# A two-layer transformer block: unread products on the array while ScalarE passes over attention 1, and all five queues in a new order

## The chip, the cores and the metric

One core of one Trainium2 chip runs the whole kernel. The metric is the time of one execution on the device in microseconds (us), as the median of several runs. The engines are TensorE (PE in the profile: matrix products, with its weight loads as PEld), VectorE (DVE), ScalarE (ACT), GpSimd (POOL), and the DMA queue that SyncE issues (SP). Each works through its own instructions in order and waits on semaphores.

## The reference, cut to what matters

The input is 32 sequences of 256 tokens with 128 features. Each goes through four residual blocks, each behind a LayerNorm:

```
x = x + attention0(norm(x))   # 16 heads of 8, causal softmax, projection, biases
x = x + experts(norm(x))      # 8 dense experts silu(x Wg) * (x Wu) @ Wd, weighed by a routing of their own
x = x + attention1(norm(x))   # 16 heads of 8, no softmax, see below
x = x + ffn(norm(x))          # 4-bit block-quantised gate, up and down products

# attention 1, for each head
s = 16 / sqrt(8) * q @ k.T - slope * |distance|, later keys -> -10000
s = s / (|s| + 1)
p = ((s + 1) / 2) ** 2
out = (p / (p.sum() + 1e-6)) @ v
```

## The kernel before, in words

The sequences are pipelined in software. One pass of the main loop, called a body here, works on several sequences at different blocks: with body number i, `a0 = i` is in attention 0, `nx = i+1` has its score maxima taken for attention 0, `nn = i+2` gets queries and keys of attention 0, `f0 = i-1` is in the experts, `a1 = i-2` is in attention 1, `t1 = i-3` finishes attention 1 and begins the last block, and `f1 = i-4` ends it. There are 39 bodies; the ones in the middle, in which every block has a sequence, form a loop on the chip.

The order of work is written out by hand, once for each of the five queues, as a function `body` of nothing but calls such as `scores1(a1, par, 3)`. Each call waits on its semaphores and issues its few instructions. An engine never skips a call that waits.

The scores of a block are made in 8 pairs of heads. TensorE writes a pair into one of the two PSUM buffers `sc0` and `sc1`, 768 columns over 128 partitions.

- Attention 0: `scores0` (TensorE, lines 537 to 543) writes `sc1`, `exp_pair` (ScalarE, 847) reads it. The next pair waits for that pass. Between them TensorE has other products: `ups` and `gates` and `downs` of the experts (637, 627, 647), `make_qk`, `make_v`, `values`, `turn_...` (transposes), `project`.
- Attention 1: `scores1` writes `sc0` and `sc1` in turn. ScalarE passes over each pair four times: `a1_abs` (854), `a1_rcp`, which is a logarithm (860) and an exponential (862), and, after VectorE's product `g_pair` (1178), `square` (867). GpSimd masks the pair (`prob_pair`, 1499), and `values` (581) reads it. `scores1(p)` waits for `g_pair(p-2)`. The ring `rcp` has two buffers.
- At the end of a body TensorE turns the quantised hidden values of the last block (`f1_turn`, 672, two halves; ScalarE copies each out at 898 and 899 in `f1_copy_hT`) and the score maxima (`turn_max`, 520; ScalarE's `copy_max`), makes `values("a1", a1, 1)`, `f1_gate` (654) and `f1_project` (679), and then the first half of the experts' gates, `gates(a0, 0)` (627). That one waits for `g_pair(a1, 6)`, and `gates(f0, 1)` at the start of the next body for `g_pair(a1, 7)`, since both write into the score buffers. `f1_up` (660) is behind it.
- `copy_out`, `copy_onT` and `copy_xT` are ScalarE's copies out of PSUM that the projection and the next block's input wait for. `route` makes the routing's logits, `route_exp` (884) reads them. GpSimd's `add_bias` (1485) waits for `residual` of attention 0 (VectorE, 1205), and `apply_norm` and `prob_pair` are queued behind it.

## Time and profile before

| what | value |
|---|---|
| median of 3 runs | 1925.53 us (1925.25 to 1926.58) |
| the profiled execution | 1928.93 us |
| its span, first to last instruction | 1927.2 us |
| mean granted TensorE clock | 0.785 of 2.4 GHz |

The span is 1.7 us less than its execution's own time, and that execution is 3.4 us longer than the median. In the windows below, the granted clock is 1.00 for 2.4 GHz and 0.50 for 1.2 GHz. Busy time of matmuls overlaps its successor's start, so TensorE shows as busy wherever products follow each other without a wait.

### The profile page before, as it was taken

What the parts mean: (1) busy time and instruction counts of PE and PEld (TensorE: products, weight loads), DVE (VectorE), ACT (ScalarE), POOL (GpSimd) and SP (SyncE); (2) the same over time, 40 slices, a digit from 0 to 9 for tenths busy, and PEclk for the clock granted to TensorE, in tenths of its full rate; (3) what the DMA queues carried; (4) which work ended last, traced back from release to release, by engine and by line L of the source; (5) the groups of instructions that cost most, each with busy time, mean ns of one, the idle gap of its engine ahead of it and who ended that gap; (6) DMA issues with size and microseconds to landing.
All of it is one profiled execution on the core that took longest, in us unless ns stands there. A gap on an engine that the chain in (4) does not pass through costs nothing. (4 is left out here: it accounts for less than half of the span.)

```text
span 1927.2 us, 42365 instructions
## 1 busy us (share of the span) xinstructions
PE 1566.5 (81%) x13837; PEld 1048.5 (54%) x13837; DVE 1397.5 (73%) x3592; ACT 1392.5 (72%) x2061; POOL 808.9 (42%) x1029
## 2 busy tenths in 40 slices
PE   1577888888888989888888998888889898887544
PEld 0255556555556666555556665555566665554322
DVE  6355677777877877777877777778778777776544
ACT  3236777788777777887777777887777778777662
POOL 3033345444444445445444454444444454344311
PEclk9977788777778887777788877777788877787766
DMA  3122222222122212212222221221222222211100
GB/s 90 42 70 75 75 66 69 67 64 69 52 76 77 75 63 66 66 63 58 71 76 77 68 67 65 65 69 52 76 77 75 62 66 68 62 39 38 50 28 9
DMA packets 106569, 122.44 MB, mean 64 GB/s; under 512 B 20420, under 2 KB 89700, under 8 KB 102408
## 3 DMA queue, kind: packets, MB, share of 16 engines
q1 hardware_dynamic: 106504, 121.62, 20.6%
q8 instruction: 35, 0.57, 0.1%
q14 instruction: 30, 0.25, 0.0%
HBM read 90.79 MB, written 29.62 MB: 62 GB/s over the span
## 5 line engine op out<-in xcount | busy, mean ns | idle before, releaser
L847 ACT ACTIVATE work<-sc 128x768 f32<-128x768 f32 x256 | 208.0, 812 | 212.0 <-PE sc L543 212.0
L1178 DVE SCALAR_TENSOR_TENSOR work<-sc,work 128x768 f32<-128x768 f32 x256 | 241.8, 954 | 136.0 <-ACT work L862 105.7
L1147 DVE TENSOR_REDUCE mx<-max_scores 128x6 f32<-128x768 f32 x256 | 243.9, 953 | 86.6 <-PE max_scores L511 85.0
L1521 POOL TENSOR_TENSOR work<-work,wts_all 128x512 f32<-128x512 f32 x128 | 220.0, 1738 | 203.5 <-DVE work L1270 202.0
L581 PE MATMUL ot<-work,V_a 128*32 128x256 f32 (+1 forms) x4096 | 256.1, 381 | 35.2 <-POOL work L1499 34.7
L1499 POOL TENSOR_SCALAR_AFFINE_SELECT work<-work 128x512 f32<-128x512 f32 x256 | 162.9, 642 | 280.1 <-ACT work L867 279.7
L854 ACT ACTIVATE work<-sc,mhalf 128x768 f32<-128x768 f32 x256 | 227.9, 890 | 43.7 <-PE sc L543 42.5
L862 ACT ACTIVATE work<-work 128x768 f32<-128x768 f32 x256 | 215.7, 843 | 8.2
L860 ACT ACTIVATE work<-work 128x768 f32<-128x768 f32 x256 | 215.8, 843 | 3.1
L867 ACT ACTIVATE work<-work 128x768 f32<-128x768 f32 x256 | 213.7, 836 | 0.0
L581 PEld LDWEIGHTS ot<-work,V_a 128*32 128x32 f32 x4096 | 123.2, 122 | 145.6 <-issue 111.6
L540 PE MATMUL sc<-QS_a,KS_a 64*128 64x256 bf16 x1024 | 158.9, 313 | 50.9 <-DVE work L1178 33.6
L1485 POOL TENSOR_TENSOR xb<-x_in,bo 128x256 f32<-128x256 f32 x32 | 25.8, 807 | 296.8 <-DVE x_a L1205 296.8
L505 PE MATMUL max_scores<-causal,identb 64*128 64x256 bf16 (+1 forms) x512 | 112.6, 311 | 35.1 <-DVE mx L1147 33.1
L1469 POOL TENSOR_SCALAR veps<-mv 128x2 f32<-128x2 f32 x128 | 46.0, 360 | 223.8 <-DVE mv L1109 216.0
L647 PE MATMUL sc<-Wd,work 128*128 128x128 f32 x1024 | 139.2, 284 | 0.7 <-DVE work L1270 0.7
L637 PE MATMUL sc<-xT,Wu 128*128 128x256 f32 x512 | 137.9, 392 | 0.7 <-DVE work L1270 0.6
L1476 POOL TENSOR_SCALAR xh<-x_a,mv,rstd 128x128 f32<-128x128 f32 x128 | 126.6, 995 | 15.8 <-POOL rstd L1471 15.8
L647 PEld LDWEIGHTS sc<-Wd,work 128*128 128x128 f32 x1024 | 121.4, 191 | 15.5 <-issue 14.6
L543 PE MATMUL sc<-QS_a,KS_a 64*128 64x128 bf16 x1024 | 128.7, 247 | 0.0
L627 PE MATMUL sc<-xT,Wg 128*128 128x256 f32 x512 | 123.0, 395 | 3.4 <-DVE work L1178 3.4
L505 PE MATMUL max_scores<-causal_x,identb_x 64*128 64x256 bf16 (+1 forms) x512 | 110.8, 311 | 0.0
(193 smaller groups left out, 3626.2 us busy)
## 6 DMA issues: line engine op xcount, KB each, us to landing
wts_all<-wts_dram SPq DMA_DIRECT2D x32, 1024.0 KB, 4.9
parts_a<-qkp_a SPq DMA_DIRECT2D x128, 192.0 KB, 2.1
QS_a<-parts_a SPq DMA_DIRECT2D x128, 96.0 KB
KS_a<-parts_a SPq DMA_DIRECT2D x128, 96.0 KB
QS_a<-parts_a SPq DMA_DIRECT2D x128, 64.0 KB
KS_a<-parts_a SPq DMA_DIRECT2D x128, 64.0 KB
x_in<-in_x SPq DMA_DIRECT2D x32, 128.0 KB, 2.2
QS_a<-parts_a SPq DMA_DIRECT2D x128, 32.0 KB
```

What stands on the lines that cost most here:

```text
L505: mm(diag, eye[rows[j], :], tri_[rows[j], None, k0:P].to_broadcast([HALF, 2, P - k0]), start=low, stop=False, skip_group_check=True, tile_ ...
L581: last = mm(o[:, 0:cols], V[a][:, t, h, :], src, start=g % 2 == 0 and t == 0, stop=g % 2 == 1 and t == 1, tile_position=(0, c), skip_group ...
L647: last = mm(SC[0][:, t, 0:D], hg[:, e, t * P:(t + 1) * P], Wd[:, e, :], start=e == 0, stop=e == E - 1)
L847: A(PT["a0"][p % RING0][:], SC[1][:, :, 0:BLK], ACT.Exp, scale=DH ** -0.5).then_inc(at["a0", "p_exp"], 1)
L854: A(r, SC[(p + 1) % 2][:, :, 0:BLK], ACT.Abs, bias=mhalf[:, 0:1]).then_inc(s_abs, 1)
L860: A(r, r, ACT.Ln, bias=1.0).then_inc(s_log, 1)
L862: A(r, r, ACT.Exp, scale=-1.0).then_inc(s_rcp, 1)
L867: A(z, z, ACT.Square).then_inc(s_gg, 1)
L1147: V_.tensor_reduce(mx3[:, 2 * p:2 * p + 2, :], MX[:, :, 0:BLK].rearrange("p j (b k) -> p j b k", k=P), AX.X, ALU.max).then_inc(s_max_read, 1)
L1178: V_.scalar_tensor_tensor(PT["a1"][p % RING1][:], SC[(p + 1) % 2][:, :, 0:BLK], 0.5, rcp[p % RRING][:], ALU.max, ALU.mult).then_inc(s_g, 1)
L1499: return G.affine_select(out=z, in_=z, compare_op=ALU.is_ge, fill=fill, base=0, pattern=[[0, 2], [0, 2], [1, P]], channel_multiplier=-1)
L1521: G.tensor_tensor(z, z, wts_all[:, :, 2 * u:2 * u + 2].rearrange("p t e -> p e t"), ALU.mult).then_inc(s_weighed, 1)
```

## The change

It adds two functions on TensorE. `keep_streaming(n, k)` waits until `on_ready` of attention 0 has been given for sequence n, and issues k products of a 128 x 128 bf16 identity with 256 columns of itself into the right half of the PSUM tile `ot`; `start=False` adds to what is there. `stream_early(n, k)` waits for `x_ready[3]` and writes such products into the left half of `mm_b`. Nobody reads either result. Every call has k = 3. A full body has 24 calls of `keep_streaming` and 5 of `stream_early`: one after `gates(f0, 1)` at the start, the other 28 between `scores1(a1, par, 0)` and `gates(a0, 0)`. The unused function `warm` goes.

And it orders all five queues anew. No instruction of the computation is added or dropped. Among the moves: TensorE turns the input of attention 1 ahead of `gates(f0, 1)`, and puts `make_qk` of attention 0 ahead of `scores0(1)` and `make_v` of attention 1 behind it; ScalarE takes `a1_rcp(6)` ahead of `route_weights`, and has `a1_rcp(7)`, `f1_silu_gate` and `square(6)` at the top of the next body with `silu_gates` behind them; VectorE takes the later parts of `route_weights` behind `g_pair(7)`; GpSimd has `add_bias` behind the second `prob_pair`. Blank lines, indentation and unchanged lines away from an edit are cut here, with a line of dots in their place.

```diff
@@ -400,6 +400,8 @@
...
     odd = 1 - par
+    if isinstance(i, int) and i == -2:
+        place_rows()
     if active(a1):
...
@@ -414,8 +416,6 @@
...
         store(f1)
-    if isinstance(i, int) and i == -2:
-        place_rows()
...
@@ -608,10 +608,19 @@
...
-def warm(k):
+def keep_streaming(n, k):
+    pe.wait_ge(at["a0", "on_ready"], count(n))
     for _ in range(k):
-        mm(MX[:, 1, BLK:BLK + P], identb[:], causalT[:], start=True, stop=True, skip_group_check=True)
+        mm(OT[:, T:2 * T], identb[:], identb[:, None, :].to_broadcast([P, 2, P]), start=False, stop=True,
+           skip_group_check=True)
+def stream_early(n, k):
+    pe.wait_ge(x_ready[3], count(n))
+    for _ in range(k):
+        mm(MB[:, 0:T], identb[:], identb[:, None, :].to_broadcast([P, 2, P]), start=True, stop=True,
+           skip_group_check=True)
...
@@ -683,47 +692,45 @@
...
     odd = 1 - par
+    if active(a1):
+        turn_x(2, a1, MB)
     if active(f0):
         gates(f0, 1)
+        keep_streaming(f0, 3)
     if active(f1):
         f1_up(f1)
-    if active(a1):
-        turn_x(2, a1, MB)
     if active(t1):
         values("a1", t1, 2)
-    if active(a0):
-        scores0(a0, par, 0)
     if active(a1):
...
         turn_x(0, nn, MA)
+    if active(t1):
+        values("a1", t1, 3)
+    if active(a0):
+        scores0(a0, par, 0)
     if active(f0):
         ups(f0, 0)
-    if active(t1):
-        values("a1", t1, 3)
-    if active(f0):
         ups(f0, 1)
-    if active(t1):
-        turn_out("a1", t1)
-    if active(a1):
-        make_v("a1", a1, par)
-    if active(a0):
-        scores0(a0, par, 1)
     if active(nn):
         make_qk("a0", nn, par)
+    if active(a0):
+        scores0(a0, par, 1)
+    if active(a1):
+        make_v("a1", a1, par)
+    if active(t1):
+        turn_out("a1", t1)
+    if isinstance(i, int) and i == -2:
+        turn_fp4_weights()
+    if active(a0):
+        scores0(a0, par, 2)
     if active(f0):
         ups(f0, 2)
-    if active(a0):
-        scores0(a0, par, 2)
-    if isinstance(i, int) and i == -2:
-        turn_fp4_weights()
-    if active(f0):
         ups(f0, 3)
+    if active(t1):
+        turn_normalised("a1", t1)
     if active(a0):
         scores0(a0, par, 3)
-    if active(t1):
-        turn_normalised("a1", t1)
-    if active(a0):
         values("a0", a0, 0)
...
@@ -737,10 +744,10 @@
...
         downs(f0, 1)
+    if active(a0):
+        scores0(a0, par, 6)
     if active(nx):
         max_pair(nx, odd, 1)
-    if active(a0):
-        scores0(a0, par, 6)
     if active(f0):
...
@@ -749,37 +756,65 @@
...
         scores1(a1, par, 0)
+    if active(t1):
+        stream_early(t1, 3)
+    if active(a1):
+        scores1(a1, par, 1)
     if active(a0):
...
         values("a0", a0, 3)
-    if active(a1):
-        scores1(a1, par, 1)
     if active(nx):
         max_pair(nx, odd, 2)
+    if active(t1):
+        stream_early(t1, 3)
+        stream_early(t1, 3)
+        stream_early(t1, 3)
+    if active(a1):
+        scores1(a1, par, 2)
     if active(a0):
         turn_out("a0", a0)
-    if active(a1):
-        scores1(a1, par, 2)
+    if active(t1):
+        stream_early(t1, 3)
     if active(a0):
         turn_normalised("a0", a0)
+    if active(a1):
+        scores1(a1, par, 3)
+    if active(a0):
+        keep_streaming(a0, 3)
+        keep_streaming(a0, 3)
         project("a0", a0)
-    if active(a1):
-        scores1(a1, par, 3)
+        keep_streaming(a0, 3)
+        keep_streaming(a0, 3)
     if active(nx):
         max_pair(nx, odd, 3)
+    if active(a0):
+        keep_streaming(a0, 3)
+        keep_streaming(a0, 3)
+    if active(a1):
+        scores1(a1, par, 4)
+    if active(nx):
         make_v("a0", nx, odd)
-    if active(a1):
-        scores1(a1, par, 4)
+    if active(a0):
+        keep_streaming(a0, 3)
     if active(nx):
         max_pair(nx, odd, 4)
+    if active(a0):
+        keep_streaming(a0, 3)
+        keep_streaming(a0, 3)
+    if active(nx):
+        max_pair(nx, odd, 5)
     if active(t1):
         turn_x(3, t1, MB)
-    if active(nx):
-        max_pair(nx, odd, 5)
+    if active(a0):
+        keep_streaming(a0, 3)
     if active(a1):
         scores1(a1, par, 5)
+    if active(a0):
+        keep_streaming(a0, 3)
     if active(nx):
         max_pair(nx, odd, 6)
+    if active(a0):
+        keep_streaming(a0, 3)
     if active(a1):
...
@@ -788,12 +823,26 @@
...
         route(a0)
+        keep_streaming(a0, 3)
     if active(a1):
         scores1(a1, par, 6)
-        scores1(a1, par, 7)
+    if active(a0):
+        keep_streaming(a0, 3)
+        keep_streaming(a0, 3)
     if active(f1):
         f1_turn(f1, 0)
+    if active(a1):
+        scores1(a1, par, 7)
+    if active(a0):
+        keep_streaming(a0, 3)
+        keep_streaming(a0, 3)
+        keep_streaming(a0, 3)
+        keep_streaming(a0, 3)
+        keep_streaming(a0, 3)
+    if active(f1):
         f1_turn(f1, 1)
+    if active(a0):
+        keep_streaming(a0, 3)
     if active(nx):
...
@@ -803,6 +852,8 @@
...
     if active(a0):
+        keep_streaming(a0, 3)
+        keep_streaming(a0, 3)
         gates(a0, 0)
...
@@ -901,28 +952,35 @@
...
     odd = 1 - par
+    if active(t1):
+        a1_rcp(t1, 7)
+    if active(f1):
+        f1_silu_gate(f1)
+    if active(t1):
+        square(t1, 6)
+    if active(a1):
+        copy_xT(2, a1, MB)
+    if active(t1):
+        square(t1, 7)
     if active(f0):
         silu_gates(f0, 0)
-    if active(t1):
-        square(t1, 7)
-    if active(a1):
-        copy_xT(2, a1, MB)
-    if active(f0):
         silu_gates(f0, 1)
-    nc.scalar.preload_act_table_set("natural_log_exp_and_others")
     if active(a1):
         copy_qk("a1", a1)
-    if active(t1):
-        copy_out("a1", t1)
-    if active(a0):
-        exp_pair(a0, 0)
     if active(nn):
         copy_x0T(nn, par)
+    nc.scalar.preload_act_table_set("natural_log_exp_and_others")
+    if active(a0):
+        exp_pair(a0, 0)
+    if active(t1):
+        copy_out("a1", t1)
     if active(a0):
...
         copy_qk("a0", nn)
+    if isinstance(i, int) and i == -2:
+        spread_slopes()
     if active(t1):
...
@@ -934,12 +992,10 @@
...
         a1_rcp(a1, 0)
+        a1_abs(a1, 1)
     if active(a0):
         copy_out("a0", a0)
-    if isinstance(i, int) and i == -2:
-        spread_slopes()
-    if active(a1):
-        a1_abs(a1, 1)
+    if active(a1):
         a1_rcp(a1, 1)
...
@@ -947,10 +1003,10 @@
...
         square(a1, 0)
+        square(a1, 1)
         a1_abs(a1, 3)
+        a1_abs(a1, 4)
         a1_rcp(a1, 3)
-        square(a1, 1)
-        a1_abs(a1, 4)
         square(a1, 2)
...
@@ -972,19 +1028,14 @@
...
         a1_abs(a1, 7)
+    if active(nx):
+        copy_max(nx)
     if active(f1):
         f1_copy_hT(f1, 1)
-    if active(nx):
-        copy_max(nx)
+    if active(a1):
+        a1_rcp(a1, 6)
     if active(a0):
         route_weights(a0)
-    if active(a1):
-        a1_rcp(a1, 6)
-        a1_rcp(a1, 7)
-    if active(t1):
-        f1_silu_gate(t1)
-    if active(a1):
-        square(a1, 6)
...
@@ -1318,91 +1369,87 @@
...
         f1_quant_h(f1, 4)
-        f1_quant_h(f1, 5)
     if active(a1):
         rest("a1", a1)
-    if active(f1):
-        f1_quant_h(f1, 6)
-    if active(a1):
-        split("a1", a1, 1)
     if active(f0):
...
     if active(a1):
+        split("a1", a1, 1)
         split("a1", a1, 2)
+    if active(f1):
+        f1_quant_h(f1, 5)
+        f1_quant_h(f1, 6)
+    if active(a1):
+        copy_v("a1", a1)
     if active(f0):
         hidden(f0, 1)
-    if active(a1):
-        copy_v("a1", a1)
     if active(t1):
...
         f1_quant_h(f1, 7)
+    if active(f0):
+        hidden(f0, 3)
     if active(nn):
         rest("a0", nn)
-    if active(f0):
-        hidden(f0, 3)
-    if active(t1):
-        residual("a1", t1, odd)
-        norm(3, t1)
-    if active(nx):
-        read_max(nx, 0)
+        split("a0", nn, 1)
     if active(f1):
         f1_quant_h(f1, 8)
-    if active(nx):
-        read_max(nx, 1)
+    if active(t1):
+        residual("a1", t1, odd)
+    if active(nx):
+        read_max(nx, 0)
+    if active(t1):
+        norm(3, t1)
     if active(f1):
         f1_quant_h(f1, 9)
-    if active(nn):
-        split("a0", nn, 1)
-    if active(t1):
-        f1_quant_x(t1, 0)
+    if active(nx):
+        read_max(nx, 1)
     if active(nn):
         split("a0", nn, 2)
-    if active(t1):
-        f1_quant_x(t1, 1)
-        f1_quant_x(t1, 2)
     if active(f0):
...
     if active(t1):
-        f1_quant_x(t1, 3)
-    if active(f0):
-        norm(2, f0)
-    if active(t1):
-        f1_quant_x(t1, 4)
-    if active(a1):
-        g_pair(a1, 0)
-    if active(t1):
-        f1_quant_x(t1, 5)
-    if active(a0):
-        normalise("a0", a0)
-    if active(nx):
-        read_max(nx, 2)
-    if active(t1):
-        f1_quant_x(t1, 6)
-        f1_quant_x(t1, 7)
-    if active(a1):
-        g_pair(a1, 1)
-    if active(t1):
-        f1_quant_x(t1, 8)
-    if active(a0):
-        residual("a0", a0, par)
-    if active(t1):
-        f1_quant_x(t1, 9)
-    if active(a1):
-        g_pair(a1, 2)
-    if active(nx):
-        read_max(nx, 3)
-    if active(a0):
-        norm(1, a0)
+        f1_quant_x(t1, 0)
     if isinstance(i, int) and i == -2:
...
         scale_weights()
-    if active(nx):
+    if active(t1):
+        f1_quant_x(t1, 1)
+        f1_quant_x(t1, 2)
+        f1_quant_x(t1, 3)
+        f1_quant_x(t1, 4)
+    if active(a1):
+        g_pair(a1, 0)
+    if active(f0):
+        norm(2, f0)
+    if active(t1):
+        f1_quant_x(t1, 5)
+    if active(a0):
+        normalise("a0", a0)
+    if active(a1):
+        g_pair(a1, 1)
+    if active(nx):
+        read_max(nx, 2)
+    if active(t1):
+        f1_quant_x(t1, 6)
+        f1_quant_x(t1, 7)
+    if active(a0):
+        residual("a0", a0, par)
+    if active(a1):
+        g_pair(a1, 2)
+    if active(a0):
+        norm(1, a0)
+    if active(t1):
+        f1_quant_x(t1, 8)
+    if active(nx):
+        read_max(nx, 3)
         copy_v("a0", nx)
         read_max(nx, 4)
+    if active(t1):
+        f1_quant_x(t1, 9)
     if active(a1):
...
@@ -1410,23 +1457,26 @@
...
         g_pair(a1, 4)
+    if active(nx):
+        read_max(nx, 7)
+    if active(a1):
         g_pair(a1, 5)
     if active(nx):
-        read_max(nx, 7)
         max_parts(nx)
...
         route_weights(a0, 0)
-        route_weights(a0, 1)
     if active(e3):
...
         g_pair(a1, 6)
-        g_pair(a1, 7)
-    if active(a0):
-        route_weights(a0, 2)
     if active(f1):
         f1_residual(f1)
+    if active(a1):
+        g_pair(a1, 7)
+    if active(a0):
+        route_weights(a0, 1)
+        route_weights(a0, 2)
...
@@ -1549,20 +1599,20 @@
...
         apply_norm(3, t1)
+    if active(f0):
+        apply_norm(2, f0)
+    if active(a1):
+        prob_pair(a1, 0, square)
+    if isinstance(i, int) and i == -2:
+        clear_attention_1()
+    if active(a0):
+        apply_norm(1, a0)
+    if active(a1):
+        prob_pair(a1, 1, square)
     if active(nn):
         add_bias(nn, par)
-    if active(f0):
-        apply_norm(2, f0)
-    if active(a1):
-        prob_pair(a1, 0, square)
-    if active(a0):
-        apply_norm(1, a0)
-    if active(a1):
-        prob_pair(a1, 1, square)
+    if active(a1):
         prob_pair(a1, 2, square)
-    if isinstance(i, int) and i == -2:
-        clear_attention_1()
-    if active(a1):
         prob_pair(a1, 3, square)
...
```

## Rows read from the trace of the kernel before

**Rows 1.** The page: busy time of each engine, then TensorE's granted clock in 40 slices.
```profile
PE 1566.5 (81%) x13837; PEld 1048.5 (54%) x13837; DVE 1397.5 (73%) x3592; ACT 1392.5 (72%) x2061; POOL 808.9 (42%) x1029
...
PEclk9977788777778887777788877777788877787766
```

**Rows 2.** The residual of attention 0 (line 1205), once in each body, from 1000 to 1500 us.
```profile
L1205 DVE TENSOR_TENSOR x_a<-mm_b,xb x9: 424/425/425, 1052.1 to 1489.0; 128x256 f32<-128x256 f32 x9
```

**Rows 3.** Windows of one body: length, busy us of each engine (count), granted clock, DMA share, GB/s.
```profile
1019.07:1043.60 24.53, 24.53 (x245) 18.37 (x244) 18.14 (x39) 14.58 (x21) 13.68 (x13) 1.00 0.29 97
989.00:1019.07 30.07, 23.88 (x192) 14.22 (x191) 24.59 (x73) 28.11 (x44) 11.36 (x19) 0.60 0.15 44
991.00:994.67 3.67, 1.59 (x19) 0.93 (x14) 2.98 (x10) 3.57 (x6) 0.00 (x0) 0.96 0.41 113
994.67:1018.10 23.43, 19.32 (x127) 11.04 (x127) 18.75 (x54) 22.06 (x37) 10.39 (x17) 0.50 0.13 39
```

**Rows 4.** Timeline of TensorE with the full clock: start, us, operation (count).
```profile
1019.07 3.62 PE L627 MATMUL sc<-xT,Wg 128*128 128x256 f32 x16
1022.52 1.35 PE L660 MATMUL max_scores<-WguT,xT 128*128 128x352 f32 x4
...
1024.02 0.86 PE L581 MATMUL ot<-work,V_a 128*32 128x256 f32 x16
...
1024.98 0.27 PE L540 MATMUL sc<-QS_a,KS_a 64*128 64x256 bf16 x2
1025.09 0.22 PE L543 MATMUL sc<-QS_a,KS_a 64*128 64x128 bf16 x2
```

**Rows 5.** Waits of ScalarE from 1019 to 1044 us: total, times, longest.
```profile
ACT work L847 <- PE sc L543: 6.5, 6, 2.0
```

**Rows 6.** Waits of ScalarE from 989 to 1019 us.
```profile
ACT eneg L884 <- PE mm_b L619: 0.6, 1, 0.6
ACT xT L829 <- PE mm_b L462: 0.5, 1, 0.5
```

**Rows 7.** Timeline of all engines at the end of attention 1, half clock.
```profile
1012.10 0.90 PE L672 MATMUL mm_b<-ident,hq 128*128 128x128 f32 x3 [0.71 <-ACT hqT L899]
...
1012.93 0.41 PE L520 MATMUL max_scores<-identb,mparts 128*48 128x128 bf16 x2
...
1013.27 1.51 PE L581 MATMUL ot<-work,V_a 128*32 128x256 f32 x16
...
1014.13 0.24 ACT L888 ACTIVATE wexp<-dist 128x16 f32<-128x16 f32 x1
...
1014.71 2.72 PE L654 MATMUL max_scores<-WguT,xT 128*128 128x352 f32 x4
...
1015.24 0.84 ACT L862 ACTIVATE work<-work 128x768 f32<-128x768 f32 x1
...
1016.20 0.96 DVE L1178 SCALAR_TENSOR_TENSOR work<-sc,work 128x768 f32<-128x768 f32 x1 [0.15 <-ACT work L862]
...
1017.22 2.01 PE L679 MATMUL mm_b<-WdT,hqT 128*128 128x128 f32 x12
...
1019.07 0.38 PE L627 MATMUL sc<-xT,Wg 128*128 128x256 f32 x1
```

**Rows 8.** Timeline of TensorE: the first scores of attention 1.
```profile
1043.60 0.28 PE L540 MATMUL sc<-QS_a,KS_a 64*128 64x256 bf16 x2
```

**Rows 9.** Waits of TensorE from 994.67 to 1018.10 us.
```profile
PE ot L581 <- POOL work L1499: 1.2, 1, 1.2
...
PE mm_b L672 <- ACT hqT L899: 0.7, 1, 0.7
```

**Rows 10.** Waits of GpSimd over the whole span.
```profile
POOL xb L1485 <- DVE x_a L1205: 296.8, 30, 20.0
```

**Rows 11.** Windows of the bodies 0 and 1, without attention 1.
```profile
90.00:138.00 48.00, 37.20 (x383) 25.47 (x378) 26.74 (x77) 17.73 (x27) 11.78 (x14) 0.85 0.21 66
138.00:182.00 44.00, 34.83 (x302) 24.65 (x302) 24.35 (x73) 21.91 (x33) 14.64 (x18) 0.77 0.29 90
```

More of the change, by code:

```diff
@@ L726, in body @@
                 if active(a0):
+                    scores0(a0, par, 3)
                     values("a0", a0, 0)
@@ L1551, in body @@
                     apply_norm(3, t1)
-                if active(nn):
-                    add_bias(nn, par)
                 if active(f0):
@@ L1557, in body @@
                     prob_pair(a1, 0, square)
+                if isinstance(i, int) and i == -2:
+                    clear_attention_1()
                 if active(a0):
@@ L1561, in body @@
                     prob_pair(a1, 1, square)
+                if active(nn):
+                    add_bias(nn, par)
+                if active(a1):
                     prob_pair(a1, 2, square)
-                if isinstance(i, int) and i == -2:
-                    clear_attention_1()
-                if active(a1):
                     prob_pair(a1, 3, square)
```

39 lines of the change are left out of this document (19 added, 20 removed).

## The prediction

> **What bounds the kernel now.** The page alone misleads: TensorE is busy 81%, VectorE 73%, ScalarE 72%, and the granted clock swings between 7 and 9 tenths [rows 1]. So I went from the page to one body in the middle. The residual of attention 0 comes once in a body: nine of them from 1052.1 to 1489.0 us make a period of 436.9 / 8 = 54.61 us [rows 2]. Then I cut a body where the waits change.
>
> The first part runs from `gates(a0, 0)` at 1019.07 to the first scores of attention 1 at 1043.60, 24.53 us [rows 7, 8]. TensorE is busy for all of it, at the full clock, and ScalarE for 14.58 us only [rows 3]. ScalarE waits six times, 6.5 us, for scores of attention 0 [rows 5]. TensorE bounds this part.
>
> The second part is the other 30.08 us. ScalarE is busy for 28.11 us of it, VectorE for 24.59 [rows 3]. The clock falls to half at 994.67, after a stretch of 3.67 us in which TensorE was busy 1.59, and is half for 23.43 us [rows 3]. ScalarE waits in it only for `turn_x(1)`, 0.5 us, and for `route`, 0.6 us [rows 6]. So most of what the half clock slows is hidden behind ScalarE's passes. It shows at the end. `g_pair(6)` is over at 1016.20 + 0.96 = 1017.16, which is what `gates(a0, 0)` waits for, but TensorE goes without a pause through `values`, `f1_gate` and `f1_project` from 1013.27 and reaches the gates at 1019.07 [rows 7]. That is 1.91 us in which TensorE at half clock is the last one.
>
> **What a product costs.** A bf16 product with 256 columns is not in the trace on all 128 rows of the array. The nearest is `scores0` on 64 rows: 256 columns at 1024.98, the next at 1025.09, so 0.11 us at the full clock [rows 4]. From above it is bounded by the float32 products of the gates, 128 rows, 256 columns, a weight load each: 3.62 / 16 = 0.23 us, less the last one's tail 0.22 [rows 4]. I take 0.11, since those float32 products show no fixed time for their loads: with 352 columns they take 1.35 / 4 = 0.34 us, 1.5 times the 0.23, where the columns give 1.375 [rows 4]. A call of three is 0.33 us then, 0.65 at half clock. From below the price is nothing: 28 of the 29 calls stand where TensorE waits for others anyway.
>
> By the Trainium skill (TensorE: Matmul & The Clock Gate, Part 3, and its section on LDWEIGHTS) a weight load overlaps running products only where the row group differs, and takes the columns divided by 1.2 ns, 107 ns here; all these products use the same rows, so each would cost about 0.22 us and a call 0.65 us. The rows on the gates speak against it, as their loads use the same rows too. What it would do is the third rival below.
>
> **The first part after the change.** The set of products between `gates(a0, 0)` and `scores1(0)` is the same, in another order, plus one call behind `gates(f0, 1)`: 24.53 + 0.33 = 24.86 us. The order makes no new stall that I find. ScalarE has `a1_rcp(7)`, `f1_silu_gate` with its table load, a square and the copy ahead of `silu_gates`, but it has 10 us of slack here [rows 3], and `scores0(0)`, which needs `silu_gates(0)`, moves behind `f1_up`, two `values` and `make_qk`.
>
> **The second part after the change, clock held.** From 30.08 us I take
> - 1.91 us, the tail of TensorE behind `g_pair(6)`;
> - 1.1 us, ScalarE's two waits [rows 6]. One is for a transpose behind `values(a1, 0)`, whose own wait for GpSimd, 1.2 us [rows 9], goes too: `add_bias` no longer stands ahead of `apply_norm` and `prob_pair(0)`. It waits for line 1205, 296.8 us in 30 bodies [rows 10], with these queued behind it;
> - 0.23 us, ScalarE's two small exponentials of the routing, now behind `a1_rcp(6)` instead of ahead [rows 7].
>
> That leaves 26.8 us. Put back what the products cost on the path:
> - Five calls in a row stand between `scores1(7)` and `f1_turn(1)`, 1.65 us, and `turn_max` is behind them with another call. From the end of `f1_turn(0)` TensorE needs 0.25 (scores) + 1.65 + 0.45 (turn, half of 0.90 [rows 7]) + 0.33 + 0.2 (half of 0.41) = 2.9 us until ScalarE can do `copy_max`. Behind `route` TensorE has three calls, scores and the turn, 1.7 us, and ScalarE the routing's exponential, a square and an absolute, 2.0, so it comes to `f1_copy_hT(0)` 0.3 us after that turn. There it has some 0.5 us, a square and an absolute, 0.75 us each at their spacing: 2.3 us. It waits 0.6 us.
> - From `turn_max` on TensorE has `values`, `f1_gate`, `f1_project` and two calls. At full clock: 0.86 [rows 4], 2.72 / 2 = 1.36, about 2.01 / 2 = 1.0 [rows 7], 0.66, together 3.9 us. ScalarE and VectorE need for `copy_max`, `f1_copy_hT(1)`, `a1_rcp(6)` and `g_pair(6)` 0.3 + 0.5 + 1.7 + 1.0 = 3.5 us, partly from rows of the same kinds [rows 7]. The rest is 0.3 with rounding.
>
> So 26.8 + 0.9 = 27.7 us. The other 20 calls fall into gaps that ScalarE covers.
>
> **Sum.** Period 24.86 + 27.7 = 52.56, against 54.61: 2.05 us less. Bodies 3 to 30 have all blocks, 28 of them: 57 us less. Bodies 0 and 1 have 23 calls and no attention 1: 23 x 0.33 = 7.6 us of TensorE each, of which I put 3 on the path, as TensorE is busy 37.20 of 48 and 34.83 of 44 us there [rows 11]: 6 us back, bounds nothing and 15. Span 1927.2 - 51 = 1876 us. The profiled execution, 1928.9, is 1.7 us over its span and 3.4 over the median, so I take the difference to the median: 1925.5 - 51 = 1874 us.
>
> Bounds while the mechanism holds: no product on the path and none in the first part paid gives 24.53 + 26.8 = 51.33, 28 x 3.28 = 92 us less, 1834 us. One more microsecond of waits in each part's order and 15 us in bodies 0 and 1 leave 28 x 1.05 = 29 less 15, 1911 us.
>
> **Rivals.**
> 1. *The clock is not held.* Place: the chain behind `f1_turn(0)`. At half clock it already ends last, from 1012.10 to 1019.07 [rows 7]. Three calls in it add 1.95 us, and the row of five 3.25 us less the 0.7 that `f1_turn(1)` waited [rows 9]: 4.5 us, and 0.3 in the first part. 28 x 4.8 = 134 us, with 12 in bodies 0 and 1 about 2070 us. It decides from the point where 2.05 / (2.05 + 4.8) = 3 bodies in 10 run their end at half clock. For it: TensorE still waits for ScalarE between calls. Against: in the 3.67 us ahead of the fall four calls come in, 1.3 us of products onto 1.59 busy, and over the second part 28 calls, 9 us. Chance 0.10.
> 2. *The new order makes waits worth the gain.* Five queues change at once; VectorE is busy 18.14 of 24.53 and 24.59 of 30.07 us [rows 3], so a late `hidden` or `g_pair` finds little slack. 2 us per body and the result is 1915 to 1940 us. For it: `f1_silu_gate` now stands ahead of `silu_gates`. Against: every handover I followed had over 0.3 us. Chance 0.07.
> 3. *Each product costs 0.22 us*, the bound from above [rows 4]. The row of five and the three calls ahead make ScalarE wait 3.5 us instead of 0.6, the tail 1.0 instead of 0.3, the first part 0.65: 25.18 + 31.3 = 56.5 us, 28 x 1.9 = 53 and 12 more, 1990 us. The float32 products' times speak against it [rows 4]. Chance 0.04. The page's rule on weight loads, above, would give this case.
>
> **How the numbers follow.** The forecast has 0.79, with its own range 1834 to 1911. The range for all goes up to 1930 to take in most of the second rival; below 1832 and above 1930 are some 0.18. About 0.2% (4 us) is what a measurement can tell from no change. Faster: 0.79 and a little of the second rival, 0.80. Same: 0.04. Slower: 0.16.
>
> **What would show it.** Clock 1.00 through attention 1 and mean granted clock near 1. A period of the residual near 52.6 us. No gap between `g_pair(6)` and `gates(a0, 0)` over 0.4 us. A wait of ScalarE for `turn_max` (line 842) of about 0.6 us per body. Spacing of the new products 0.11 us. The first part near 24.9 us. Granted clock of 0.5 at `f1_gate` would prove me wrong on the clock; a first part over 26 us would prove me wrong on the order.

## The result, and the profile after

The changed kernel takes 1904.02 us, median of 4 runs (1901.83 to 1910.11), against 1925.51 (1925.25 to 1926.58) for the kernel before, which by now had four runs: a ratio of 0.9892, with a 95% interval of 0.9869 to 0.9916. It is 21.5 us faster; 51 were forecast. The profiled execution took 1905.14 us, its span 1903.4, so 23.8 us less span than before.

The page of after: busy time, granted clock in 40 slices, and the group of new products on `ot`.

```profile
PE 1655.7 (87%) x16621; PEld 1155.9 (61%) x16621; DVE 1440.3 (76%) x3592; ACT 1386.4 (73%) x2062; POOL 775.0 (41%) x1029
...
PEclk9999999999999999999999999999999999999766
...
L615 PE MATMUL ot<-identb 128*128 128x256 bf16 x2304 | 327.9, 275 | 0.0
```

TensorE is busy for 89 us more, and the clock, which swung in [rows 1], stands at 9 tenths or more until the last bodies. The last line is the products on `ot`: 24 calls x 3 x 32 sequences = 2304. Its 275 ns are the mean duration of one, which overlaps its successor. The residual of attention 0 from 1000 to 1500 us:

```profile
L1256 DVE TENSOR_TENSOR x_a<-mm_b,xb x9: 424/425/425, 1041.6 to 1471.0; 128x256 f32<-128x256 f32 x9
```

The period here is 429.4 / 8 = 53.68 us, against 54.61 in [rows 2]. Two bodies in this stretch took 55.00 and 55.68 us; the median of the 27 periods from body 3 to body 30 is 53.37. Windows of after: the two parts of one body, cut as in [rows 3] at `gates(a0, 0)` and at the first scores of attention 1, then two stretches of 3.4 us of a later body (length, busy us of each engine with its count, granted clock, DMA share, GB/s):

```profile
1007.39:1032.82 25.43, 25.08 (x248) 18.52 (x247) 21.10 (x48) 16.08 (x23) 12.18 (x14) 1.00 0.30 94
1032.82:1060.77 27.95, 25.32 (x275) 16.94 (x276) 22.73 (x64) 26.38 (x42) 11.56 (x19) 1.00 0.16 50
1090.09:1093.50 3.41, 1.93 (x17) 1.09 (x17) 3.15 (x11) 3.37 (x7) 1.76 (x4) 1.00 0.33 115
1093.50:1096.90 3.40, 3.40 (x19) 2.48 (x19) 2.06 (x5) 3.37 (x5) 1.37 (x2) 0.50 0.37 113
```

The first part grew from 24.53 to 25.43 us, the second shrank from 30.07 to 27.95, and both are at full clock now. The last two rows are one of only two falls of the clock between 300 and 1700 us: TensorE was busy 1.93 of 3.41 us, and then had half clock for 3.40. Before, each body had some 24 us of half clock, 23.43 of them in the window of [rows 3]. Such a fall made its body 1.6 and 2.4 us longer.

One call of new products, and the scores maxima behind it (timeline of TensorE, after):

```profile
1011.07 0.49 PE L615 MATMUL ot<-identb 128*128 128x256 bf16 x3
1011.40 1.05 PE L669 MATMUL max_scores<-WguT,xT 128*128 128x352 f32 x3
```

The call takes 1011.40 - 1011.07 = 0.33 us, as forecast from the rows on `scores0` [rows 4].

Waits of after: who waited at which line, for whom; us in total, times, longest.

```profile
ACT mT L893 <- PE max_scores L520: 55.7, 32, 26.2
...
PE max_scores L505 <- DMA KS_a<-parts_a: 18.0, 1, 18.0
```

The first row is ScalarE waiting for `turn_max`. Its three longest waits, 26.2, 2.9 and 2.9 us, are at the start. The same row from 300 to 1700 us:

```profile
ACT mT L893 <- PE max_scores L520: 21.6, 26, 0.8
```

That is 21.6 / 26 = 0.83 us in each full body. The second row above is new and is at the start: 18.0 us of TensorE for keys of sequence 0.

### The profile page after: what moved, and what is told of

It is laid out like the page before. It is cut to its first block and busy times, and to the rows that moved or that the text cites. A ratio compares the mean times of both kernels' runs of the same rounds, so it can differ in the third digit from the quotient of the medians.

```text
span 1903.4 us, 47982 instructions
## 1 busy us (share of the span) xinstructions
PE 1655.7 (87%) x16621; PEld 1155.9 (61%) x16621; DVE 1440.3 (76%) x3592; ACT 1386.4 (73%) x2062; POOL 775.0 (41%) x1029
## 3 DMA queue, kind: packets, MB, share of 16 engines
HBM read 90.79 MB, written 29.62 MB: 63 GB/s over the span
## 5 line engine op out<-in xcount | busy, mean ns | idle before, releaser
L615 PE MATMUL ot<-identb 128*128 128x256 bf16 x2304 | 327.9, 275 | 0.0
L1571 POOL TENSOR_TENSOR work<-work,wts_all 128x512 f32<-128x512 f32 x128 | 213.9, 1673 | 253.1 <-DVE work L1321 175.6
L615 PEld LDWEIGHTS ot<-identb 128*128 128x128 bf16 x2304 | 209.0, 99 | 59.4 <-issue 35.0
L581 PE MATMUL ot<-work,V_a 128*32 128x256 f32 (+1 forms) x4096 | 217.4, 336 | 0.8 <-POOL work L1549 0.7
L1519 POOL TENSOR_SCALAR veps<-mv 128x2 f32<-128x2 f32 x128 | 40.4, 315 | 416.0 <-DVE mv L1160 413.5
L540 PE MATMUL sc<-QS_a,KS_a 64*128 64x256 bf16 x1024 | 144.9, 280 | 53.5 <-DVE work L1229 40.2
L581 PEld LDWEIGHTS ot<-work,V_a 128*32 128x32 f32 x4096 | 109.9, 110 | 94.4 <-issue 32.8
L505 PE MATMUL max_scores<-causal,identb 64*128 64x256 bf16 (+1 forms) x512 | 87.9, 251 | 45.1 <-DVE mx L1198 24.4
L540 PEld LDWEIGHTS sc<-QS_a,KS_a 64*128 64x128 bf16 x1024 | 50.0, 94 | 115.1 <-DVE work L1229 68.6
L646 PEld LDWEIGHTS sc<-xT,Wu 128*128 128x128 f32 x512 | 89.8, 189 | 43.0 <-DVE work L1321 24.3
```

What stands on the lines that cost most here:

```text
L581: last = mm(o[:, 0:cols], V[a][:, t, h, :], src, start=g % 2 == 0 and t == 0, stop=g % 2 == 1 and t == 1, tile_position=(0, c), skip_group ...
L615: mm(OT[:, T:2 * T], identb[:], identb[:, None, :].to_broadcast([P, 2, P]), start=False, stop=True, skip_group_check=True)
L646: last = mm(SC[0][:, u % 2, (e % 2) * T:(e % 2 + 1) * T], Wu[:, e, :], xT[1][:], start=True, stop=True)
L1571: G.tensor_tensor(z, z, wts_all[:, :, 2 * u:2 * u + 2].rearrange("p t e -> p e t"), ALU.mult).then_inc(s_weighed, 1)
```

## The experiments

Beside each ratio stands its 95% interval; all are against the kernel before, run on the same chip. That kernel took 1925.5 us beside after and 1926.4 to 1927.8 beside the experiments, so where a run is said to take less than after, 2 us of it say nothing. Undisturbed bodies are compared part by part: the first from `gates(a0, 0)` to ScalarE's first `a1_abs` (before 24.99 us, forecast 24.86 + 0.46 = 25.32, after 25.87), the second from there to the next `gates(a0, 0)` (29.62, 27.24, 27.50).

### e1_rows_back: the start

`place_rows` issues 28 DMAs on SyncE, once. Before, the keys of sequence 0 went ahead of them (SyncE's issues, kernel before):

```profile
31.97 0.92 SPq L357 DMA_DIRECT2D parts_a<-qkp_a  x2
...
42.53 0.76 SPq L348 DMA_DIRECT2D KS_a<-ones  x1
...
62.32 0.73 SPq L348 DMA_DIRECT2D KS_a<-work  x1
```

After, they stand behind:

```profile
37.16 0.82 SPq L348 DMA_DIRECT2D KS_a<-ones  x1
...
56.55 0.73 SPq L348 DMA_DIRECT2D KS_a<-work  x1
57.48 0.93 SPq L357 DMA_DIRECT2D parts_a<-qkp_a  x2
```

The issues of `place_rows` take 57.28 - 37.16 = 20.1 us of the queue, 0.54 to 0.83 each, and `parts_a` of sequence 0 leaves at 57.48 instead of 31.97.

```diff
-    if isinstance(i, int) and i == -2:
-        place_rows()
     if active(a1):
...
         store(f1)
+    if isinstance(i, int) and i == -2:
+        place_rows()
```

> The changed kernel with place_rows (28 DMA issues of SyncE) back at the end of body -2. First theory: the issues stand ahead of the parts of sequence 0 in SyncE's queue, and delayed the first gates(a0, 0) from 110.4 to 124.7 us. With them back it comes at about 111 us, and the kernel takes 1904 - 14 = 1890 us, or up to 1896 if bodies 1 to 3 give some back. Rival: the start is late because of the new orders of the other queues or the products; then the first gates stay near 124 us and the time near 1904 us.

Measured: 1895.12 us (1894.03 to 1900.0), 0.9841 [0.9822, 0.986], 8.9 less than after. The first `gates(a0, 0)` came at 114.2 us; after had it at 124.7, before at 110.4. So that one moved call costs 10.5 us at the start, and 8.9 of them are still there in the time.

### e2_hidden_early: is `hidden(f0, 1)` late because of its place?

In the first part TensorE has a new gap of 0.28 to 0.52 us at `ups(f0, 3)`, which waits for `hidden(f0, 1)`. Its new place is behind `copy_v`. This run swaps the two on VectorE:

```diff
-    if active(a1):
-        copy_v("a1", a1)
     if active(f0):
         hidden(f0, 1)
+    if active(a1):
+        copy_v("a1", a1)
```

> The changed kernel with hidden(f0, 1) of VectorE ahead of copy_v(a1), as in the kernel before. First theory: ups(3) waits for hidden(f0, 1), a gap of 0.45 us on TensorE in most bodies. With the swap the gap at ups(3) goes, the first part falls from 25.86 to about 25.45 us, and the kernel takes about 1904 - 25 x 0.4 = 1894 us. Rival: the first part is longer for other reasons (the products, contention), so the gap turns up at the next wait and the time stays at 1904 us.

Measured: 1904.68 us (1901.9 to 1906.51), 0.9889 [0.9873, 0.9906]: nothing. Waits of TensorE from 960 to 1600 us, 12 bodies, of after:

```profile
PE mm_b L602 <- DVE on_a L1244: 9.6, 12, 0.8
...
PE sc L646 <- DVE work L1321: 3.4, 10, 0.5
```

and of this run:

```profile
PE mm_b L602 <- DVE on_a L1244: 11.6, 21, 0.8
```

The wait at `ups` (line 646) is all but gone, and the wait for the normalised output of attention 1 (line 602) comes 21 times instead of 12 and 2.0 us more in total. The first part is still mostly 25.75 to 26.0. VectorE itself is late, whatever is behind. The order of these two calls isn't the cause.

### The instruction that grew

So I looked for VectorE instructions whose duration changed. Line 1132 of before is `split`, and it is the same in all 64 cases (ns, least, median, most):

```profile
L1132 DVE TENSOR_TENSOR qkp_a<-qkr_a,qkp_a x64: 680/681/693, 31.1 to 1840.5; 128x512 bf16<-128x512 f32 x64
```

After, as line 1183:

```profile
L1183 DVE TENSOR_TENSOR qkp_a<-qkr_a,qkp_a x64: 674/692/1903, 30.6 to 1818.1; 128x512 bf16<-128x512 f32 x64
```

A body with the long one (timeline of after):

```profile
1018.03 1.52 POOL L1571 TENSOR_TENSOR work<-work,wts_all 128x512 f32<-128x512 f32 x1 [5.42 <-DVE work L1321]
...
1018.21 1.89 DVE L1183 TENSOR_TENSOR qkp_a<-qkr_a,qkp_a 128x512 bf16<-128x512 f32 x1
...
1021.41 0.68 DVE L1321 TENSOR_TENSOR work<-sc,work 128x512 f32<-128x512 f32 x1
...
1022.15 0.48 PE L646 MATMUL sc<-xT,Wu 128*128 128x256 f32 x1 [0.28 <-DVE work L1321]
```

and one without it:

```profile
1180.18 0.69 DVE L1183 TENSOR_TENSOR qkp_a<-qkr_a,qkp_a 128x512 bf16<-128x512 f32 x1
...
1181.53 1.73 POOL L1571 TENSOR_TENSOR work<-work,wts_all 128x512 f32<-128x512 f32 x1 [7.04 <-DMA wts_all<-wts_dram]
```

In the first, GpSimd's weighing of the experts (line 1571, released by `hidden(f0, 0)`) begins 0.18 us ahead of `split(a1, 2)` and takes 1.52 us; the split ends 0.55 us behind it and has taken 1.89 instead of 0.69. In the second the weights of the experts come late by DMA, GpSimd starts 1.35 us behind the split, and the split is short. Such bodies (20 and 24) have periods of 52.67 us and a first part of 25.17. Of the 26 bodies between 300 and 1700 us, 18 have the long split, and in most of the others one of the quantising instructions right behind it (lines 1064 and 1066) takes 1.7 to 1.9 us instead. Before, `split(a1, 1)` stood ahead of `hidden(f0, 0)` and `split(a1, 2)` right behind it; now 0.42 us of `split(a1, 1)` come between, enough for GpSimd to be first. The Trainium skill (SBUF — State Buffer, section "SBUF: two separate sides") says that VectorE and GpSimd share a pair of ports under an exclusive lock, so that a VectorE instruction with two SBUF inputs waits for the whole of a GpSimd one that reads SBUF and came first. These rows agree: 1.20 us more, of the 1.34 us that GpSimd still had to go.

### e5_split_ahead and e6_top_as_before: is it this overlap?

The first puts `split(a1, 1)` ahead of `hidden(f0, 0)` again and leaves the rest. The second restores the whole top of VectorE's queue, with `f1_quant_h(5)` and `(6)` around `rest`:

```diff
+    if active(f1):
+        f1_quant_h(f1, 5)          # e6 only
     if active(a1):
         rest("a1", a1)
+    if active(f1):
+        f1_quant_h(f1, 6)          # e6 only
+    if active(a1):
+        split("a1", a1, 1)         # e5 and e6
     if active(f0):
         hidden(f0, 0)
     if active(a1):
-        split("a1", a1, 1)
         split("a1", a1, 2)
-    if active(f1):
-        f1_quant_h(f1, 5)          # e6 only
-        f1_quant_h(f1, 6)          # e6 only
-    if active(a1):                 # e6: behind hidden(f0, 1)
-        copy_v("a1", a1)
     if active(f0):
         hidden(f0, 1)
```

> The changed kernel with hidden(f0, 0) of VectorE between the two halves of split(a1) instead of ahead of both. Theory: the second half (line 1183, two SBUF inputs) takes 1.9 us instead of 0.69 because GpSimd's weigh(0), released by hidden(0), has begun 0.2 us ahead of it. Now it starts before weigh(0) and takes 0.69. But f1_quant_h(5) and (6), which follow, are SBUF to SBUF too and one of them should then take 1.2 us more, so the gain is small: 1900 to 1904 us. Rival (VectorE is late for another reason): the second half of split stays near 1.9 us.

> The changed kernel with the top of VectorE's queue in the order of before: f1_quant_h(5), rest, f1_quant_h(6), first half of split(a1), hidden(0), second half, hidden(1), copy_v. Theory: behind hidden(0) stand only one SBUF operation, which starts at once, and then operations that read PSUM, so nothing is stretched by weigh(0): second half of split 0.69 us, no gap at ups(3) or turn_normalised, first part 25.3 us, period 52.8, 1904 - 25 x 0.55 = 1890 us. Rival: the gap turns up at another wait again, as in the run that only moved hidden(1), and the time stays at 1904 us.

e5 measured 1899.68 us (1898.37 to 1902.53), 0.9863 [0.9848, 0.9879]. The split is short again, but the quantising instruction of line 1064 behind it now meets GpSimd. The two lines in this run:

```profile
L1183 DVE TENSOR_TENSOR qkp_a<-qkr_a,qkp_a x64: 674/680/727, 30.8 to 1812.0; 128x512 bf16<-128x512 f32 x64
```

```profile
L1064 DVE TENSOR_SCALAR qm<-qv x67: 257/422/1861, 15.6 to 1883.6; 128x256 int32<-128x256 int32 x32, 128x704 int32<-128x704 int32 x32, 88x512 int32<-88x512 int32 x2, 128x352 int32<-128x352 int32 x1
```

The longest quantising instruction takes 1861 ns; between 300 and 1700 us it is stretched to 1.85 or more in 20 of 26 bodies, in after in 2. The gap at `ups(f0, 3)` stays, at 0.3 to 0.44 us. The stall was passed on and not removed. The median is 4.3 less than that of after all the same; how much of that is more than the spread between groups of runs, I didn't follow.

e6 measured 1896.41 us (1893.41 to 1903.25), 0.9844 [0.9823, 0.9864], 7.6 less than after. Line 1064 in this run:

```profile
L1064 DVE TENSOR_SCALAR qm<-qv x67: 259/422/529, 14.7 to 1882.5; 128x256 int32<-128x256 int32 x32, 128x704 int32<-128x704 int32 x32, 88x512 int32<-88x512 int32 x2, 128x352 int32<-128x352 int32 x1
```

Its longest is 529 ns, the gap at `ups` is gone, and the first part is mostly 25.3 to 25.5 (median 25.41), where after has 25.87 and the forecast had 25.32. That shows the cause of 0.46 of the 0.55 us. It isn't worth 27 x 0.5 = 14 us here: four falls of the clock instead of two, and in 15 of the bodies 4 to 28 TensorE now waits 0.15 to 1.05 us for the keys of attention 1.

### e3_no_products and e4_products_only: which half of the change holds the clock?

e3 is the new order with every call of `keep_streaming` and `stream_early` taken out. e4 is the old order of all queues with the 29 calls put in at the like places. Its core:

```diff
     if active(f0):
         gates(f0, 1)
+        keep_streaming(f0, 3)
...
         f1_turn(f1, 0)
+    if active(a0):
+        keep_streaming(a0, 3)
...
+        keep_streaming(a0, 3)
+    if active(f1):
         f1_turn(f1, 1)
```

> The changed kernel with all 29 calls of unread products left out, the new order kept. First theory: the products are what holds the clock; without them it falls in each body as before, the second part goes back from 27.5 to about 29.5 us, the period to 54.6 or more, and with the start still 14 us late the kernel takes 1930 to 1945 us. Rival (the order gives the gain and the products only cost): faster than 1904 us.

> The kernel before with the 29 calls put between the same neighbours, no queue in a new order. First theory: clock held, start not late (first gates at 111 to 116 us), first part 25.3 us, second 27.5 to 27.9, period about 53.0 and time near 1880 us: faster than the changed kernel. Rival (the products need the new order to pay): 1904 us or more.

e3 measured 1939.77 us (1938.92 to 1943.97), 1.0073 [1.0056, 1.009]. Windows from 960 to 1620 us, first of e3, then of e4:

```profile
960.00:1620.00 660.00, 577.41 (x5208) 378.36 (x5206) 540.81 (x1329) 517.86 (x775) 293.41 (x379) 0.81 0.22 67
```

```profile
960.00:1620.00 660.00, 611.42 (x6208) 431.97 (x6207) 511.03 (x1316) 511.59 (x766) 297.93 (x368) 0.97 0.23 69
```

e3 has the half clock for 20.5 us of each body, and its usual parts are 25.5 and 29.1 us. So the order alone makes the kernel 12.5 us slower than the kernel before beside it (1927.28). That loss is ahead of the first `gates(a0, 0)`, which come at 123.9 us against 110.4, mostly by `place_rows` (e1): the 27 bodies behind body 3 take 1475.4 us in e3 and 1474.2 before. The products are worth 1939.8 - 1904.0 = 36 us in the new order.

e4 measured 1924.67 us over 10 runs (1915.84 to 1934.0), 0.9988 [0.9966, 1.001]: no difference from before, where 1880 was expected, and the widest spread of all. Its undisturbed body is the best of the three, 53.07 us, with a first part of exactly 25.32. But it has 14 falls of the clock between 300 and 1700 us, 61 us of half clock, where after has two and 6.8 us. This profiled execution is one of the slower ones, 1933.46 us at a mean granted clock of 0.957; the ten have 0.955 to 0.965, those of after 0.971 to 0.975. The residual of attention 0 in it:

```profile
L1258 DVE TENSOR_TENSOR x_a<-mm_b,xb x9: 417/418/421, 1048.6 to 1489.0; 128x256 f32<-128x256 f32 x9
```

440.4 / 8 = 55.05 us a body. These 29 calls at these places in the old order don't hold the clock reliably, and I had given the new order no part in that. Of the 14 falls 13 begin 43.6 to 46.4 us behind `gates(a0, 0)`; those of after are at 32.7 and 33.3. What stands ahead of that place is a wait of `values(a1, 0)` for GpSimd, in every body (TensorE's waits from 300 to 1700 us of e4):

```profile
PE ot L581 <- POOL work L1552: 26.5, 25, 1.1
```

In after, and in e3, `add_bias` stands behind the second `prob_pair`, and the row isn't there. In body 17 of e4, in the 4.10 us from 1055.70 to 1059.80 ahead of a fall, TensorE is busy for 2.27 us; at the like place of body 17 of after it is busy for 3.58. No run gave the old order one more call in that wait, or moved `add_bias` alone, so which part of the new order holds the clock is read from these traces and not shown. Nor does the wait decide by itself: it is the same 1.06 us in the 12 bodies that don't fall. A second wait, 1.1 to 1.6 us at `gates(f0, 1)`, comes in eight bodies, five of them behind a fall; why one body falls and the next doesn't stays open.

### e7_extra_call: the last two falls

One call more ahead of `turn_normalised(a0)`, where the fall at 1093.50 began:

```diff
     if active(t1):
         stream_early(t1, 3)
+        stream_early(t1, 3)
     if active(a0):
         turn_normalised("a0", a0)
```

> The changed kernel with one more call of stream_early ahead of turn_normalised(a0), where TensorE waits 0.97 us. Theory: the clock is lost in a few bodies (2 in the profile, about 1.6 to 2.3 us each) in the stretch around this wait; 0.33 us more of products there, inside a wait, costs nothing and the falls go: 1904 - 4 = 1900 us, and a narrower spread over the runs. Rival (falls come from elsewhere, or the call costs its 0.33 us): 1904 to 1913 us.

Measured: 1900.56 us (1898.11 to 1902.59), 0.9861 [0.9845, 0.9877], 3.5 less than after. No fall is left between 300 and 1700 us; after's two had made their bodies 1.6 + 2.4 = 4.0 us longer. One execution of each says little, as the number differs between kernels whose TensorE queue is the same: 2, 2, 1, 1 and 4 in after, e1, e2, e5 and e6. Of their ten falls nine begin 32.1 to 33.3 us behind `gates(a0, 0)`, and so do the two of e8. The profiled executions of the five kernels with the extra call (e7, e9 to e12) have one in all, in body 28 of e11, at 34.4 us.

### e8_row_of_two: what the five calls in a row cost

```diff
     if active(a0):
-        keep_streaming(a0, 3)
-        keep_streaming(a0, 3)
-        keep_streaming(a0, 3)
         keep_streaming(a0, 3)
         keep_streaming(a0, 3)
     if active(f1):
         f1_turn(f1, 1)
```

> The changed kernel with two instead of five calls in the row between scores1(7) and f1_turn(1). Theory: TensorE gets to turn_max 1.0 us earlier, ScalarE's wait there (0.8 us) goes, and the second part falls from 27.50 to about 26.9 us if the clock stays: 28 x 0.6 = 17 us, 1887 us. Rival: the wait is for the quantised hidden values or the maxima of VectorE, or the clock falls more often with fewer products; then 1900 us or more.

Measured: 1876.03 us (1873.42 to 1881.6), 0.9735 [0.9715, 0.9754], 28.0 less than after. Its wait of ScalarE for `turn_max`, and its residual:

```profile
ACT mT L890 <- PE max_scores L520: 30.4, 3, 26.3
```

```profile
L1253 DVE TENSOR_TENSOR x_a<-mm_b,xb x9: 424/425/426, 1032.2 to 1453.5; 128x256 f32<-128x256 f32 x9
```

The wait of 0.83 us in each full body is gone, all but three at the start, and the second part is 26.52 instead of 27.50, 0.98 less for three calls of 0.33. All their time was on the path. The clock still fell only twice, so those three calls weren't what held it.

### e9_all_three, e10_quant_later, e11_later_row_of_two: towards a better version

e9 puts the edits of e1, e6 and e7 together. e10 is e9 with two quantising steps moved from ahead of the parts of attention 1 to behind `hidden(f0, 2)`:

```diff
-    if active(f1):
-        f1_quant_h(f1, 5)
     if active(a1):
         rest("a1", a1)
-    if active(f1):
-        f1_quant_h(f1, 6)
...
     if active(f1):
+        f1_quant_h(f1, 5)
+        f1_quant_h(f1, 6)
         f1_quant_h(f1, 7)
```

e11 is e10 with the row of two of e8.

> place_rows back, the top of VectorE's queue as before, and the extra call, all on the changed kernel. Theory: the three add up: 1904 - 9 (as measured for place_rows) - 14 - 4 = 1877 us, about the 1874 us that was forecast for the change. Rival: one bound hides behind the other and the sum is less than half of that, over 1890 us.

> As e9_all_three, with f1_quant_h(5) and (6) moved from ahead of the parts of attention 1 to just ahead of f1_quant_h(7). In e9_all_three the first scores of attention 1 wait 0.3 to 0.5 us, in some bodies 2, for the stacked keys, whose chain (two stores, twelve issues of SyncE) starts at the end of split(a1), 12.3 us into the body. Theory: that chain is the next limit of the first part; it now starts 1 us earlier, the wait goes, and the first part falls from 25.4 or more to 25.2 us: 1892 - 8 = 1884 us. Rival: the two quantising steps now collide with GpSimd's weighing and make hidden(3) late, so the gap turns up at another wait: 1892 us or more.

> e10_quant_later with two calls in that row as in e8_row_of_two. Theory: both gains add, 1884 - 15 = about 1869 us, below the 1874 us forecast for the change. Rival: the second part is held by VectorE or the clock falls; 1884 us or more.

e9 measured 1892.27 us (1884.11 to 1897.51), 0.9818 [0.9793, 0.9842]; 1877 was expected, and the three gains alone add up to 20.0, which would be 1884. Two of its five runs took that, the profiled one (1884.22) among them. What ends the first part now (waits over the whole span, then SyncE's issues of two bodies in e9):

```profile
PE sc L540 <- DMA KS_a<-parts_a: 25.1, 24, 8.5
```

```profile
1164.18 0.91 SPq L357 DMA_DIRECT2D parts_a<-qkp_a  x2
1166.97 0.75 SPq L373 DMA_DIRECT2D QS_a<-parts_a  x1
...
1216.99 0.90 SPq L357 DMA_DIRECT2D parts_a<-qkp_a  x2
1221.27 0.74 SPq L373 DMA_DIRECT2D QS_a<-parts_a  x1
```

With VectorE in time, TensorE waits for the stacked keys of attention 1 in 24 places, 8.5 of the 25.1 us in the last bodies. They go out to DRAM and come back by 12 issues of some 0.28 to 0.75 us each. In the upper body the way back begins 2.8 us behind the start of the way out, in the lower one 4.3: the store landed late, and the scores with it, by 1.5 us. Of the bodies 4 to 28 of e9 three have such a late store (bodies 19, 21 and 23); in after and in e6 none has. What delays it stays open.

e10 measured 1904.46 us (1902.68 to 1905.2), 0.9878 [0.9861, 0.9894], 12 more than e9. TensorE's new wait in it, 960 to 1600 us:

```profile
PE max_scores L505 <- DVE qkr_a L1170: 15.5, 12, 1.6
```

`max_pair(nx, 0)` waits for `rest` of attention 0, which is now behind the two quantising calls, 1.3 us in every body. And the stall was passed on once more: GpSimd's second weighing now begins ahead of the second of these steps, line 1067. From 300 to 1700 us:

```profile
L1067 DVE TENSOR_SCALAR qm<-qm x52: 283/1048/1751, 319.5 to 1686.3; 128x704 f32<-128x704 f32 x26, 128x256 f32<-128x256 f32 x26
```

In each of the 26 bodies the step of 704 columns takes 1.73 us or more; in e9 none takes over 0.53. So the wait of 1.3 us is the same collision at another place, which was the rival. e11 measured 1877.5 us (1873.1 to 1878.94), 0.9735 [0.9719, 0.9751], 27.0 less than e10: the row of five costs the same 1.0 us per body in a first part of 26.5 us as in one of 25.9.

### e12_all_four: a version that beats both

It is e9 with the row of two of e8; no other edit.

> e9_all_three (place_rows back, top of VectorE's queue as before, the extra call) with two calls instead of five in the row ahead of f1_turn(1). Theory: the four are independent terms: 1892 - 28 = about 1864 us, with a first part of 25.3 to 25.9 us and a second of 26.5. Rival: with the second part shorter the stacked keys of attention 1, which already arrive late in e9_all_three, come later against TensorE and take the gain of the first part back: 1873 us or more.

Measured: 1852.47 us (1850.41 to 1856.03), 0.9627 [0.9614, 0.964]: 74 us less than the kernel before beside it (1926.44) and 51.6 less than after. Its residual, and two of its waits:

```profile
L1254 DVE TENSOR_TENSOR x_a<-mm_b,xb x10: 424/424/426, 1009.3 to 1477.7; 128x256 f32<-128x256 f32 x10
```

```profile
ACT mT L891 <- PE max_scores L520: 22.1, 3, 18.0
...
PE sc L540 <- DMA KS_a<-parts_a: 20.8, 22, 8.2
```

468.4 / 9 = 52.04 us a body, with a usual first part of 25.44 and a second of 26.52, and no fall of the clock between 300 and 1700 us. The wait for the keys is still there, so these bodies have a limit left. It came out 12 us under its expectation; e9, on which that rested, had a spread of 13.

## Why the prediction was right or wrong

The span went from 1927.2 to 1903.4. From `gates(a0, 0)` of body 3 to that of body 30, 27 bodies, before takes 1474.2 us and after 1444.8: 29.4 less, where 27 x 2.05 = 55.4 were forecast. The forecast for the span was 28 x 2.05 - 6 = 51.4 less, and 23.8 came, a miss of 27.6: 26.0 of it stand in these bodies, 1.3 ahead of them, where the sum has 3.95 later (6 less the 2.05 of body 3) and after is 5.2 later, and 0.3 behind them.

| step | forecast | measured |
|---|---|---|
| clock | held | 0.972; two falls of 3.4 us |
| a call of three products | 0.33 us | 0.33 us |
| first part, to `a1_abs` | 25.32 | 25.87 |
| second part, to `g_pair(6)` | 26.94 | 26.94 and 27.03 in turn |
| tail behind `g_pair(6)` | 0.3 | 0.56 and 0.47 in turn |
| ScalarE's wait for `turn_max` | 0.6 | 0.83 |
| start, up to `gates(a0, 0)` of body 3 | 6 - 2.05 = 3.95 later | 260.1 - 254.9 = 5.2 later |

**The clock is held: right**, and it is the gain: 36 us by e3. But I took it that products between the calls would do it. In e4 the same 29 calls in the old order don't do it, and what stands ahead of its falls is the wait of `values(a1, 0)` for GpSimd. The prediction had seen that the new order takes this wait away [rows 9, 10], and counted it for ScalarE only, not for the clock. So it was in part luck that the clock held. The first rival, a clock not held, fell, though it was nearer than 0.10 says: e4 is a kernel in which it half happens.

**A product takes 0.11 us: right.** The third rival fell with it. By the rule of the Trainium skill on weight loads (TensorE: Matmul & The Clock Gate, Part 3, and its section on LDWEIGHTS) a call would have been 0.65 us, an estimate. The trace doesn't agree: the call takes 0.33, with as many weight loads as matmuls (16621 each in the profile's page above).

**"The order makes no new stall that I find": this step failed.** I followed the handovers from engine to engine by order and slack, each at the duration it had before. The stall came through a duration: a VectorE instruction of 0.69 us takes 1.89 when GpSimd is ahead of it, and the new order puts it there. The first part is 0.55 over its forecast, of the 0.81 us missed in each body: 27 x 0.55 = 15 us. e6 takes 0.46 of the 0.55 back. The mechanism was my second rival, to which I gave 0.07 with 2 us per body; it had a quarter of that size, and came on top of the forecast gain and not in its place.

**The row of five and the tail were mis-sized.** I costed the row at 0.6 of ScalarE's waiting. It measures 0.83, but up to `g_pair(6)` the second part is only 0 to 0.1 over, so most of that was made up elsewhere. The tail is 0.47 to 0.56 instead of 0.3, and it isn't the row's, for with three calls less it is still 0.43 to 0.52 (e8). Together the second part is 0.26 over the forecast, 27 x 0.26 = 7 us. e8 says more of the row: three of its calls cost 0.98 us, all of their time and more than the 0.6 for all five. The sum had part of that cost in it, but I treated it as a price of the mechanism, and it wasn't needed. The two falls add 4 us. 15 + 7 + 4 = 26, the miss in these bodies.

**The start was nearly right, by errors that cancel.** In the order of SyncE's queue `place_rows` was moved ahead of the first keys, in the diff and not in my sum: 10.5 us. Another 3.8 us ahead of the first `gates(a0, 0)` are in e1 too, and I didn't take them apart. Against these, the stretch from there to the `gates` of body 3 got 9.1 us shorter; I had bodies 0 and 1 as 6 longer, and body 1 is 38.4 us before and 38.3 after. With the call back in place (e1) the `gates` of body 3 come at 249.6 us, 5.3 earlier than before. Bodies 2 and 3, in which attention 1 begins, gain 5.4 and 3.6 us: they take 47.3 and 49.8 us at a granted clock of 1.00, before 52.7 and 53.4 at 0.76 and 0.77. In e3, without the products, they take 50.5 and 54.5, so most of this too comes with the products; the sum had nothing for body 2 and 2.05 for body 3.

**What would show it** pointed both ways. The granted clock of 1.00 and the spacing of 0.11 us came as named. The period near 52.6 us didn't (53.37), nor the gap behind `g_pair(6)` of at most 0.4 us (0.47 to 0.56). The first part, cut at the first scores as in the prediction, was named as near 24.9 and is 25.43 (25.87 by the cut at `a1_abs`). That is over the forecast by more than half a microsecond and still below the 26 that I had set as proof against the order. I had set that mark too far out: at 28 bodies each 0.1 us of the first part is 2.8 us of the result.

## What to carry to other kernels

When queues are reordered, the durations of before hold only as long as the same neighbours run beside them: for every VectorE instruction with SBUF inputs ask which GpSimd instruction it would now run beside, and which of the two starts first. Filler work that holds the clock pays where an engine waits anyway; each call in a chain that ends last costs its full time, so take it out one call at a time and see whether the clock stays. A queue that only issues DMAs is an engine too: a one-time call moved ahead of the first loads costs its issues in full.

## What the runs showed of the hardware

- A stretch passes on: the VectorE instruction that met GpSimd's 1.52 us one grew, whichever it was: `split` by 1.2 us in after, and in e5 a quantising one, which has a single tensor as input, to 1861 ns from at most 529 in e6. In e10 it was the next quantising step, 1.73 us or more instead of at most 0.53 in e9.
- The same 29 calls of products gave 14 falls of the clock in one order and 1 to 4 in the other (five profiled executions), nearly all at one place in the body for each order. With one call more ahead of that place in the new order five profiled executions had a single fall in all. The 10 runs of the kernel with 14 falls spread over 18 us.
- The weight loads of the unread products don't show: 0.11 us for 128 rows and 256 columns in bf16, with a weight load in each.
- A store of keys to DRAM was followed by its loads after 2.7 to 2.9 us in 22 bodies and after 4.3 to 4.6 in three others of the same execution (e9).
